# Constants in one packed transfer, and another order of first loads and additions at the turn to the second half

### What does this kernel compute?

```python
def _L0_attn_ref(x, q_w, k_w, v_w, q_b, k_b, v_b, out_w, out_b):      # 16 heads of 128
    q = (x @ q_w.T + q_b).reshape(B, S, H, Dh).transpose(0, 2, 1, 3)   # k, v likewise
    q, k = apply_rope(q), apply_rope(k)
    probs = softmax(einsum('bhqd,bhkd->bhqk', q, k) * Dh ** -0.5, axis=-1)
    out = einsum('bhqk,bhkd->bhqd', probs, v).transpose(0, 2, 1, 3).reshape(B, S, D)
    return out @ out_w.T + out_b

def _L0_ffn_ref(hidden_states, router_weight, router_bias, w1, b1, w2, b2):
    B, S, D, DFF = (4, 4096, 2048, 8192)
    K = int(0.5 * S)                                                   # 2048, all rows of a sequence
    scores = einsum('bsd,d->bs', hidden_states, router_weight) + router_bias[0]
    top_scores, indices = top_k(scores, K)
    weights = sigmoid(top_scores)
    selected = take_along_axis(hidden_states, indices[:, :, None], axis=1)
    h = gelu(einsum('bkd,df->bkf', selected, w1) + b1)
    processed = einsum('bkf,fd->bkd', h, w2) + b2
    weighted = processed * weights[:, :, None]
    return hidden_states with weighted added at the selected rows

x = layernorm(x + _L0_attn_ref(x, ...))
x = layernorm(x + _L0_ffn_ref(x, ...))
```

### What was edited?

The ten constants become columns of one tensor `pack` of 128 x 529 floats and come in one transfer. At the turn to the second half, GpSimd issues the first two pieces of the output bias and the first block's residual, then the router's row, then makes the first block's additions, and only then loads the second block's residual. The router's row gets a place that lies over the heads' weights, which are free at that time, and no longer waits for the last attention output. VectorE makes the second block's first additions ahead of the first block's router scores.

```diff
-        idf = sb("c_idf", [128, 128], F32)
-        ones32 = sb("c_ones32", [128, 32], BF16)
...
+        pack = sb("c_pack", [128, 529], F32)
+        s_qb, s_kb, s_vb = pack[:, 0:16], pack[:, 16:32], pack[:, 32:48]
+        s_b1 = pack[:, 48:112]
+        s_rb = pack[:, 112:113]
+        idf = pack[:, 113:241]
+        ones1f = pack[0:1, 241:369]
+        idb = pack[:, 369:433].bitcast(BF16)
+        mean4 = pack[:, 433:497].bitcast(BF16)
+        ones32 = pack[:, 497:513].bitcast(BF16)
...
             buf = at("d_buf", [128, 2, 4, D], F32)
+            rwrep = at("d_rw", [128, D], F32)
             h1 = at("d_h1", [128, 64, 512], BF16)
             x1T = at("d_x1T", [128, NCK, 512], BF16)
             x1b = at("d_x1b", [128, 2, D], BF16)
-            rwrep = at("d_rw", [128, D], F32)
...
-            def add_ob(c):
+            def load_ob(c, n):
+                k = 4 * c + n
+                if k >= 2:
+                    gp.wait_ge(ob_add, 4 * (k - 1))
+                if c >= 2:
+                    gp.wait_ge(b2_add, 16 * c)
+                gp.dma_start(out=piece[:, n % 2, :], in_=obr[:, n * 512:(n + 1) * 512]).then_inc(ob_ld[n % 2], 16)
+
+            def add_ob(c, loaded=0):
                 for n in range(4):
-                    k = 4 * c + n
-                    if k >= 2:
-                        gp.wait_ge(ob_add, 4 * (k - 1))
-                    if c >= 2:
-                        gp.wait_ge(b2_add, 16 * c)
-                    gp.dma_start(out=piece[:, n % 2, :], in_=obr[:, n * 512:(n + 1) * 512]).then_inc(ob_ld[n % 2], 16)
-                    gp.wait_ge(ob_ld[n % 2], 16 * (k // 2 + 1))
+                    if n >= loaded:
+                        load_ob(c, n)
+                    gp.wait_ge(ob_ld[n % 2], 16 * ((4 * c + n) // 2 + 1))
...
             gp.wait_ge(v_mm, 4 * NH)
+            load_ob(0, 0)
+            load_ob(0, 1)
             load_x(0)
+            gp.dma_start(out=rwrep[:], in_=rwr).then_inc(rw_ld, 16)
+            add_ob(0, 2)
             load_x(1)
-            add_ob(0)
             add_ob(1)
-
-            gp.wait_ge(o_ev, 128)
-            for r in range(4):
-                gp.wait_ge(ot_sp[r], 16 * 32)
-            gp.dma_start(out=rwrep[:], in_=rwr).then_inc(rw_ld, 16)
...
-            for a, t in ((qb2, s_qb), (kb2, s_kb), (vb2, s_vb), (idfh, idf), (ones32h, ones32), (mean4h, mean4),
-                         (ones1fh, ones1f), (b1c, s_b1), (rbr, s_rb), (idbh, idb)):
-                sp.dma_start(out=t[:], in_=a).then_inc(cst, 16)
+            sp.dma_start(out=pack[:], in_=packh).then_inc(cst, 16)
             sp.dma_start(out=t_cos[:], in_=cosk).then_inc(tab_ld, 16)
...
-            pe.wait_ge(cst, 16 * 10)
+            pe.wait_ge(cst, 16)
...
             first_half()
             project(0)
+            out_add(1, 0)
             weights(0)
-            out_add(1, 0)
             sigmoid(0)
```

More of the change, by code:

```diff
@@ L37, in build_program @@
     w2u = nc.dram_tensor("w2u", [64, 128, 2048], F32, kind="ExternalInput").ap()
-    qb2 = nc.dram_tensor("qb2", [128, NCK], F32, kind="ExternalInput").ap()
-    kb2 = nc.dram_tensor("kb2", [128, NCK], F32, kind="ExternalInput").ap()
-    vb2 = nc.dram_tensor("vb2", [128, NCK], F32, kind="ExternalInput").ap()
     xres = nc.dram_tensor("xres", [BL, S, D], F32, kind="ExternalInput").ap()
@@ L44, in build_program @@
     rwr = nc.dram_tensor("rwr", [128, D], F32, kind="ExternalInput").ap()
-    b1c = nc.dram_tensor("b1c", [128, 64], F32, kind="ExternalInput").ap()
-    rbr = nc.dram_tensor("rbr", [128, 1], F32, kind="ExternalInput").ap()
-    idbh = nc.dram_tensor("idb", [128, 128], BF16, kind="ExternalInput").ap()
     cosk = nc.dram_tensor("cosk", [128, S], BF16, kind="ExternalInput").ap()
     sink = nc.dram_tensor("sink", [128, S], BF16, kind="ExternalInput").ap()
[L50 to L53, removed]
+    packh = nc.dram_tensor("pack", [128, 529], F32, kind="ExternalInput").ap()
     yt = nc.dram_tensor("yt", [BL, S, D], F32, kind="ExternalOutput").ap()
@@ L64, in build_program @@
         sb = nc.alloc_sbuf_tensor
-        idf = sb("c_idf", [128, 128], F32)
-        ones32 = sb("c_ones32", [128, 32], BF16)
[L69 to L75, removed]
+        pack = sb("c_pack", [128, 529], F32)
[7 more added lines that the diff above has]
+        ones32 = pack[:, 497:513].bitcast(BF16)
         s_rbh = sb("c_rbh", [128, 1], F32)
-        idb = sb("c_idb", [128, 128], BF16)
         s_qbs = sb("c_qbs", [128, NCK], F32)
@@ L415, in pv_sums @@
                         vi = v - 1 + i // 2
-                        mm = pe.matmul(psM[32 * i:32 * i + 32, :], ones32[:],
+                        mm = pe.matmul(psM[32 * i:32 * i + 32, :], ones32,
                                        pt[:, vi % 6, (i % 2) * 512:(i % 2 + 1) * 512],
@@ L425, in total @@
                 pe.wait_ge(sum_lo, u + 1)
-                pe.matmul(psB[:], mean4[:], lrhi[:], start=True, stop=False)
-                pe.matmul(psB[:], mean4[:], lrlo[:], start=False, stop=True).then_inc(tot_mm, 1)
+                pe.matmul(psB[:], mean4, lrhi[:], start=True, stop=False)
+                pe.matmul(psB[:], mean4, lrlo[:], start=False, stop=True).then_inc(tot_mm, 1)
             def project(p, w, k0, k1):
@@ L462, in turn_v @@
                 for i in range(4):
-                    mm = pe.transpose(turned[:, i * 128:(i + 1) * 128], vT[:, p % 2, i * 128:(i + 1) * 128], idb[:])
+                    mm = pe.transpose(turned[:, i * 128:(i + 1) * 128], vT[:, p % 2, i * 128:(i + 1) * 128], idb)
                 mm.then_inc(v_tr, 1)
@@ L480, in first_half @@
                                 pe.wait_ge(mx, 2 * m + 1)
-                                pe.transpose(psA[0:1, 0:128], maxcol[:], idf[:]).then_inc(mx_pe, 1)
+                                pe.transpose(psA[0:1, 0:128], maxcol[:], idf).then_inc(mx_pe, 1)
                             if m < NH:
@@ L488, in first_half @@
                                 pe.wait_ge(mx, 2 * m + 2)
-                                pe.matmul(psA[:, 256:257], ones1f[:], negsh1[:], start=True, stop=True).then_inc(mx_pe, 1)
+                                pe.matmul(psA[:, 256:257], ones1f, negsh1[:], start=True, stop=True).then_inc(mx_pe, 1)
                             if g == 1 and 1 <= p <= 4 * NH:
@@ L517, in turn @@
                     mm = pe.transpose(turned[:, i * 128:(i + 1) * 128],
-                                      x1b[:, t % 2, (8 * hf + i) * 128:(8 * hf + i + 1) * 128], idb[:])
+                                      x1b[:, t % 2, (8 * hf + i) * 128:(8 * hf + i + 1) * 128], idb)
                 mm.then_inc(t_mm, 1)
@@ L607, in act_program @@
         def act_program(act):
-            act.wait_ge(cst, 16 * 10)
-            act.mul(s_rbh[:], s_rb[:], 0.5).then_inc(prep_a, 1)
-            act.mul(s_qbs[:], s_qb[:], DH ** -0.5).then_inc(prep_a, 1)
+            act.wait_ge(cst, 16)
+            act.mul(s_rbh[:], s_rb, 0.5).then_inc(prep_a, 1)
+            act.mul(s_qbs[:], s_qb, DH ** -0.5).then_inc(prep_a, 1)
             def evict_qk(p, w):
@@ L750, in first_half @@
             def first_half():
-                dve.wait_ge(cst, 16 * 10)
+                dve.wait_ge(cst, 16)
                 dve.wait_ge(tab_ld, 32)
@@ L924 @@
     w1u = np.ascontiguousarray(w1.reshape(16, 128, 64, 128).transpose(2, 1, 0, 3)).reshape(64, 128, 2048)
-    qb2 = np.ascontiguousarray(np.asarray(L0_attn_q_b, f32).reshape(NCK, 128).T)
-    kb2 = np.ascontiguousarray(np.asarray(L0_attn_k_b, f32).reshape(NCK, 128).T)
-    vb2 = np.ascontiguousarray(np.asarray(L0_attn_v_b, f32).reshape(NCK, 128).T)
     rep = lambda a: np.ascontiguousarray(np.broadcast_to(np.asarray(a, f32).reshape(1, -1), (128, np.size(a))))
-    obr, b2r, rwr, rbr = rep(L0_attn_out_b), rep(L0_ffn_b2), rep(L0_ffn_router_weight), rep(L0_ffn_router_bias)
-    b1c = np.ascontiguousarray(np.asarray(L0_ffn_b1, f32).reshape(64, 128).T)
-    idf = np.eye(128, dtype=f32)
-    idb = np.eye(128, dtype=f32).astype(BF)
-    ones32 = np.ones((128, 32), BF)
-    mean4 = np.full((128, 128), 1 / 32, f32).astype(BF)
-    ones1f = np.ones((1, 128), f32)
+    obr, b2r, rwr = rep(L0_attn_out_b), rep(L0_ffn_b2), rep(L0_ffn_router_weight)
+    pack = np.zeros((128, 529), f32)
+    for i, a in enumerate((L0_attn_q_b, L0_attn_k_b, L0_attn_v_b)):
+        pack[:, 16 * i:16 * i + 16] = np.asarray(a, f32).reshape(NCK, 128).T
+    pack[:, 48:112] = np.asarray(L0_ffn_b1, f32).reshape(64, 128).T
+    pack[:, 112] = np.asarray(L0_ffn_router_bias, f32)[0]
+    pack[:, 113:241] = np.eye(128, dtype=f32)
+    pack[0, 241:369] = 1
+    pack[:, 369:433] = np.eye(128, dtype=f32).astype(BF).view(f32)
+    pack[:, 433:497] = np.full((128, 128), 1 / 32, f32).astype(BF).view(f32)
+    pack[:, 497:513] = np.ones((128, 32), BF).view(f32)
     x = np.asarray(L0_attn_x, f32)
@@ L944 @@
             xtin=xtin, xres=np.ascontiguousarray(xs), wqu=wqu, wku=wku, wvu=wvu, wou=wou, w1u=w1u, w2u=w2u,
```

(4 more changed lines are left out.)

### Where does the old version spend its time?

One profiled execution on the slowest core, in us unless ns is written; L12 is line 12 of the kernel. 1 busy time (PEld: TensorE's weight loads), 2 busy tenths in 40 slices (PEclk: granted clock), 3 DMA queues, 4 the chain that ended last, 5 costly groups with the idle time before them and its releaser, 6 DMA issues.

```text
span 6724.3 us, 84936 instructions; the slowest of 8 cores (6717.1 to 6724.3 us)
## 1 busy us (share of the span) xinstructions
PE 6518.2 (97%) x31494; PEld 2904.4 (43%) x32128; DVE 2042.5 (30%) x2874; ACT 1838.9 (27%) x1946; POOL 363.2 (5%) x509
## 2 busy tenths in 40 slices
PE   5999999999999999899999999999999999999998
PEld 2444444444444444344444444444444444444443
DVE  2555555555555555312021021021021021021001
ACT  1555555555555554220110110110110110110110
POOL 0000000000000002100100100100100100100000
PEclk9999999999999999999999999999999999999999
DMA  7444444564444314444644644644644644644544
GB/s 118 58 57 58 59 64 64 86 90 57 58 57 57 55 26 157 137 153 158 221 154 151 225 151 153 219 154 152 221 152 154 219 153 153 218 152 153 178 151 135
DMA packets 221514, 871.89 MB, mean 130 GB/s; under 512 B 27841, under 2 KB 44354, under 8 KB 208450
## 3 DMA queue, kind: packets, MB, share of 16 engines
q1 hardware_dynamic: 187058, 638.86, 29.2%
q0 software_dynamic: 34064, 227.57, 20.1%
HBM read 958.60 MB, written 125.83 MB: 161 GB/s over the span
## 4 chain that ended last, share of the span: by engine, by line
PE 93%; DMA 3%; issue 1%; another core or an unknown queue 1%; DVE 1%; POOL 1%; ACT 0%; DVEq 0%; ACTq 0%; POOLq 0%; SPq 0%
PE d_acc L506 31%; PE d_acc L566 25%; PE a_psA L447 13%; PE b_psS L394 7%; PE a_psB L447 6%; PE b_psO L408 6%; PE b_psM L416 2%; DMA d_ring<-w1u_b 2%; DMA d_piece<-obr 1%; POOL d_buf L280 0%; PE d_acc L517 0%; PE a_psB L463 0%; PE a_psB L426 0%; PE a_psB L427 0%
## 5 line engine op out<-in xcount | busy, mean ns | idle before, releaser
L506 PE MATMUL d_acc<-d_ring,d_h 128*128 128x512 bf16 x8268 | 1825.0, 379 | 33.9 <-DVE d_buf L787 21.1
L566 PE MATMUL d_acc<-d_x1T,d_ring 128*128 128x512 bf16 x8030 | 1764.8, 379 | 28.5 <-DMA d_ring<-w1u_b 17.7
L629 ACT ACTIVATE b_pt<-b_psS,c_negsh 128x1024 bf16<-128x1024 f32 x1024 | 1139.9, 1114 | 1161.8 <-PE b_psS L394 1161.2
L506 PEld LDWEIGHTS d_acc<-d_ring,d_h 128*128 128x128 bf16 x8448 | 824.0, 98 | 1008.2 <-issue 27.9
L566 PEld LDWEIGHTS d_acc<-d_x1T,d_ring 128*128 128x128 bf16 x8192 | 800.9, 98 | 990.9 <-issue 29.4
L447 PE MATMUL a_psA<-a_xt,a_w 128*128 128x512 bf16 x4090 | 1008.5, 380 | 73.7 <-DMA c_idb<-idb 69.0
L684 ACT ACTIVATE d_h<-d_acc,c_b 128x512 bf16<-128x512 f32 x512 | 352.0, 687 | 1941.2 <-PE d_acc L566 1941.1
L447 PEld LDWEIGHTS a_psA<-a_xt,a_w 128*128 128x128 bf16 x4096 | 400.3, 98 | 558.6 <-issue 98.0
L408 PE MATMUL b_psO<-b_pt,a_V 128*128 128x512 bf16 x2012 | 601.7, 379 | 4.8 <-DVE b_osb L721 2.7
L394 PE MATMUL b_psS<-a_qT,a_kT 128*128 128x512 bf16 x1931 | 588.1, 381 | 18.6 <-issue 18.6
L839 DVE SCALAR_TENSOR_TENSOR d_buf<-d_acc,c_wgt,d_buf 128x512 f32<-128x512 f32 x128 | 96.0, 751 | 1522.8 <-PE d_acc L506 1512.3
(11 more groups left out here) (72 smaller groups left out, 2441.5 us busy)
## 6 DMA issues: line engine op xcount, KB each, us to landing
d_ring<-w1u_b SPq DMA_DIRECT2D x512, 512.0 KB, 3.7
d_ring<-w2u_b SPq DMA_DIRECT2D x512, 512.0 KB, 3.5
d_ring<-wou_b SPq DMA_DIRECT2D x128, 512.0 KB, 3.7
w1u_b<-w1u POOLq DMA_DIRECT2D x64, 512.0 KB, 27.5
w2u_b<-w2u POOLq DMA_DIRECT2D x64, 512.0 KB, 27.3
d_buf<-xres POOLq DMA_DIRECT2D x32, 1024.0 KB, 18.6
yt<-d_buf POOLq DMA_DIRECT2D x32, 1024.0 KB, 11.6
a_w<-wqu POOLq DMA_DIRECT2D x32, 512.0 KB, 7.1
```

The costliest lines, as they stand in the source:

```text
L506: mm = pe.matmul(bank[t][:], lhs[:, i * 4 + kk, t * 128:(t + 1) * 128], ring[:, u % NR, kk * 512:(kk + 1) * 512], start=(i == 0 and kk == ...
L566: mm = pe.matmul(bank[jf % 4][:], ring[:, u % NR, ck * 128:(ck + 1) * 128], x1T[:, ck, :], start=(ck == 0), stop=(ck == NCK - 1))
L629: act.activation(pt[:, v % 6, :], psS[v % 2][:], AF.Exp, bias=negshift[:, n % 2:n % 2 + 1], scale=1.0).then_inc(expd, 1)
```

### What were the times without the change?

| | before |
|---|---|
| time, median of 3 runs | 6727.76 us (6725.93 to 7881.23) |
| the profiled execution's own time | 6725.88 us |
| its span, slowest core | 6724.3 us (cores 6717.1 to 6724.3) |
| TensorE busy | 6518.2 us, 97% |
| VectorE busy | 2042.5 us, 30% |
| ScalarE busy | 1838.9 us, 27% |
| GpSimd busy | 363.2 us, 5% |
| mean granted TensorE clock of the cores | 0.996 to 0.997 |

### Faster or slower?

Run time went down by 0.56%.

| | before | changed |
|---|---|---|
| lowest of 8 runs | 6725.93 us | 6676.07 us |
| median of 8 runs | 7579.75 us | 7240.03 us |
| ratio, from the fastest executions of each | 1 | 0.9944, 95% interval 0.9917 to 0.9972 |
| the profiled executions: spans of cores 4 to 7 | 6717.7 to 6724.3 us | 6669.8 to 6674.4 us |

In most of these executions the cores of one or both dies ran at a lower clock, which lengthens either kernel and fills both medians; so what follows compares cores with a mean granted clock of at least 0.995, and gives the clock where another core is read. The ratio stands for 38 us, with an interval of 19 to 56 us. On the changed kernel's side it is made of 6703.03 and 6676.07 us; in the first of these, cores 2 and 3 had a clock of 0.993 and the other six took 6668.4 to 6673.1 us. The kernel is faster, by less than 1%.

What follows compares the result with a forecast made beforehand. The prediction took TensorE, busy for 97% of the span, to bound the kernel, with activation loads binding the start. Gains of 39 us there and 12.8 at the turn made 52 off 6727.76, so 6676 us, range 6666 to 6692.

Steps and rivals of the forecast that it cites:

- packets are served in turn: At the start: the two queues' packets alternate, so the constants' 1153 rows wait for big ones; packed, they land by about 25 us.
- The last quarter's projections end the head at about 80.5 us: At the start: last activations land at about 68.5 us, their projections end the head at 80.5; 39 us gained, loads binding.
- 12.8 us gained: Turn to the second half: of TensorE's waits of 21.1 and 1.75 us, 12 us of stall stay; 12.8 us gained.
- GpSimd's additions would still be in time: At the turn: GpSimd's additions for the second block, loaded later, should still end before VectorE wants them.
- The swap on VectorE: At the turn: second block's first additions go first, 2705.2 to 2710.1 us, then scores to 2728.5; within the 12.8 us gained.
- Elsewhere nothing that it waits for changes: Outside the start and the turn: nothing that TensorE waits for changes.
- The slower case: At the turn: second block's load lands 60 us later, its additions follow; with the start bound by loads alone, 6740 us.

### Why was the prediction right or wrong?

The forecast was 6676 us: 39 us off at the start, 12.8 at the turn, nothing elsewhere. The direction was right and so was a change below 2%. The lowest of eight executions, 6676.07 us, is on the forecast; their median, 7240.03 us, is not. On cores 4 to 7 of the profiled executions 49.4 us came off, near the 52 of the sum, but that is in part luck: the two terms were too large by 8.7 us together, and 7.3 us came from a place that the sum put at nothing.

**The main cause of the gain.** The start gives 35.2 of the 49.4 us. TensorE had waited 69 us for ten small constants. They were not slow by their bytes (1.25 MB with the tables) but by their rows: the queue that carried them and the queue of the big loads take turns packet by packet. With the packed constants alone the kernel took 34.7 us less of 6717. With the packed transfer cut into 1024 rows and sent behind the tables, TensorE started at 72.6 us again and the kernel took 6719.26 us; with 128 rows in the same place it started at 26.6 us and took 6675.47. The number of transfers has a part in it: in the kernel before, ten issues left SyncE from 1.06 to 6.31 us, so most rows met a big queue that had begun, and the packed rows sent first, but in eight transfers, landed at 23.7 us instead of 4.2.

**That packets are served in turn: right, with a condition left out.** The prediction read the rule from 1600 against 1586 packets in 110 us. 782 against 782 in 50 us, with 1024 rows sent behind the tables, bears it out. Taken without a condition, the rule gave 61 us for 1024 rows sent first, ahead of the big loads; they went through in the first 6 us and cost nothing. The wait needs many rows and a queue that is already full beside them.

**The last quarter's projections end the head at about 80.5 us, "39 us gained": mis-sized, 35.2 measured.** The prediction named the wrong load as the one that binds. It took the last activations, at 68.5 us, plus 11.9 us of work. TensorE is held by the second quarter's, to 44.9 us, and then works without a wait for activations through three quarters, so the head ends at 84.9 us. So after that point TensorE bound this stage, and not the loads, as the prediction had it. The trace of before could have shown it: on core 4 the second load, issued at 3.8 us, landed 40.2 us later, at 44.1 us, and only the median of the four, 45.6 us, was read.

**"12.8 us gained" at the turn: mis-sized, 7.9 measured.** The order of events is as forecast, with one stall ahead of the first transpose; it was to be 12 us and is 11.58 on core 4, 8.94 on cores 5 and 6 and 10.67 on core 7. The sum was worked out on core 6, which had the longest stall of the kernel before, 21.1 us; there the turn fell from 142.1 to 129.5 us, by 12.6, as a shorter stall than forecast made up for slower products behind it. The prediction took this for every core. The stalls of the eight cores went from 13 to 21 us, as the router's row landed, and on cores 5 and 7, with 13.5 and 13.4 us, the turn gave only 6.3 and 3.9. Core 4, with 8.9 us, shows what the sum left out. The clock takes 1.8, as after the one long stall the first transposes and products take 6.0 us for 4.2. And VectorE is slower by 1.7 than on the same core before: its four normalisations take 7.96 us for 7.17, its first product with the router's row 3.20 for 2.29. The normalisations go with GpSimd's additions: on core 4 these last until 2667.5 us, beside the normalisations; on core 6 they end at 2661.0 us, and the four take 5.12 us. In seven of the traces one normalisation takes 1.33 to 1.39 us with no addition beside it, and mostly 2.28 to 2.30 with additions beside it throughout. For the product this is less clear, as on core 7 one took 2.28 us beside additions. No run moved the additions alone. That GpSimd's additions would still be in time was right: on core 4 the second block's load lands within 23.2 us of its issue, its first additions are done at 2643 us, and VectorE wants them at 2669.8.

**The swap on VectorE was taken as part of the gain: wrong.** With the scores put first again, and the row early, the first transpose came 4.7 us sooner on core 4, 2.2 in the mean of cores 4 to 7, and the turn took 126.9 us for 129.8. Putting the additions first exposes the tanh with its table load, 1.77 us, to TensorE, and gathers two short stalls into one long one.

**"Elsewhere nothing that it waits for changes": 7.3 us were missing.** For TensorE's work this holds; the time of the kernel changed elsewhere all the same. GpSimd's last drain went from 9202 to 1934 ns on every core, with the new order at the turn alone as well, and not with the packed constants alone. It lies on the path that sets the end. The five waits that GpSimd lost are not the cause, as the drain stayed at 1934 ns with them back. Nor is VectorE's order, which was put back in the same run. Whether it is the order of GpSimd's transfers and additions, or the place of the router's row, was not tried and stays open.

**The slower case,** a second block's load that lands 60 us later, did not come: on core 4 it landed within 23.2 us of its issue.

### What carries over to other kernels?

Count the packets of each queue in the stretch where a small load is late, not its bytes: equal counts with unequal bytes mean that the rows of the small load each wait for a row of the large one. Then make the rows few and long, or send them before the large loads begin; in one transfer either was enough here. In several transfers it was not: each adds completions and a later issue. Before a wait is credited with its length, ask what the engine will meet next, at the start the load after the next, and ahead of a product chain one long stall or two short ones.

### What was not expected of the hardware?

- 1154 small packets passed in the first 6 us of the kernel while the other queue began seven; a few us later the same rows pass one by one, 782 in 50 us.
- GpSimd's drain at the end of the program has two exact durations, 9202 and 1934 ns, the same on all eight cores of a kernel, and what it hangs on lies in the code of the turn, 4000 us earlier: GpSimd's order or the place of the router's row.
- With the scores first, two stalls of about 3 us left the 16 products between them at 3.61 us on three cores (4, 6 and 7); on the other five, after first stalls of 2.6 to 5.9 us, they took 5.1 to 6.5, and on core 6 the next 16 took 6.07. Cores 1 and 7 had first stalls of 2.56 and 2.55 us and took 5.30 and 3.61. In the changed kernel one stall of 11.58 us left the products at 5.01 us, with a granted clock of 0.78 from 2700 to 2705 us.
